# Attention and layer norm by token halves, v products in four column quadrants, four buffers aside, and maxima on the load queue

### Which function is being tuned?

```python
# x (8, 256, 512); H = 32 heads, hd = 16; M = 1792
q, k, v = ((x @ W.T + b).reshape(b_, l, 32, 16).transpose(0, 2, 1, 3) for W, b in ...)
scores = jnp.where(causal, einsum('bhqd,bhkd->bhqk', q, k) / 4, -inf)
o = einsum('bhqk,bhkd->bhqd', softmax(scores), v).transpose(0, 2, 1, 3).reshape(b_, l, 512) @ Wo.T + bo
x = layernorm(x + o)
Wg, Wu, Wd = (NF4_CODE[codes].reshape(-1, 64) * absmax[:, None] for each)
x = layernorm(x + (silu(x @ Wg.T) * (x @ Wu.T)) @ Wd.T)
```

### Which lines change?

1. Loads: the query and key weights come by feature tile (512 KB for both) rather than by matrix; code tiles are loaded earlier, since `w_rest` is filled in another order of slots; wo is loaded after the second half's maxima.
2. The maxima are turned so that one row of `max_rows` holds all 256 queries of a head, and are sent by SyncE in 2 DMAs for each half of the heads, where GpSimd had 4.
3. v is stored in blocks of 32 columns per head, with zeros in 16 of them. Two pairs that lie two apart are weighed together: four column quadrants of TensorE take four heads, and the sums come from products of `pt` with a matrix of zeros and ones into the other 256 columns of the same bank. ScalarE's copies of the sums are gone; the reciprocal reads PSUM and one multiply over 128 partitions takes the place of four over 32. `pt` has 4 buffers instead of 3.
4. The last feature tile of attention, output projection, residual, norm, transposition and the first two hidden tiles go by token halves of 128. The output projection writes 256 columns at a time.
5. In the feed-forward part `hid` has 4 buffers. The second token half's down products of the last four hidden tiles come last, in two column halves, behind the first half's last product.
6. Dequantisation has four buffers aside (`ASIDE`), and its steps have another order: the last bend of tile u - 1 follows the first of tile u. `FILLS` deals them out anew: 34 of the 70 ScalarE steps are ahead of the second token half's copy of `xt`, and 36 behind, where 29 and 41 were before.

```diff
-ASIDE = 2
+ASIDE = 4
...
-ACT_STEPS = [(0, 0), (1, 0), (0, 1), (0, 2), (0, 3)]
+def act_order():
+    steps = []
+    for u in range(MT):
+        steps += [(u, 0, 0)] + [(u - 1, 0, 3)] * (u > 0) + [(u, 0, 1), (u, 1, 0), (u, 0, 2)]
+    return steps + [(MT - 1, 0, 3)]
...
+        steps = [("codes", 0), ("codes", 1), ("codes", 2), *scales(0), ("codes", 3), *scales(1)]
+        steps += [("codes", u) for u in range(4, 7)]
+        for u in range(2, MT):
+            steps += scales(u) + [("codes", n) for n in (u + 5,) if n < MT]
...
-    'sp': [0, 0, 1, 0, 1, 5, 0, 35],
-    'act': [0, 0, 0, 0, 0, 0, 0, 2, 0, 2, 0, 2, 0, 1, 0, 1, 3, 4, 0, 0, 0, 0, 1, 0, 1, 0, 0, 0, 1, 0, 0, 0, 0, 1, 1,
-         0, 0, 1, 8, 0, 0, 2, 4, 4, 4, 4, 4, 4, 4, 4, 4, 3, 0, 0, 0],
...
+    'sp': [1, 1, 0, 0, 9, 0, 0, 31],
+    'act': [0, 0, 0, 0, 0, 1, 0, 2, 0, 2, 0, 2, 0, 2, 0, 2, 4, 4, 0, 0, 0, 1, 0, 0, 0, 1, 0, 1, 0, 1, 0, 1, 0, 7, 3,
+         0, 0, 3, 4, 3, 4, 3, 4, 3, 4, 3, 4, 1, 0, 0],
...
+            def load_maxima(half):
+                sp.wait_ge(rows_copied, half + 1)
+                sp.wait_ge(reduced, HALF * (half + 1))
+                for e in range(2):
+                    row = stack_q[64 * e + 3 * HD:64 * e + 3 * HD + 1, HALF * half:HALF * (half + 1)]
+                    sp.dma_start(row.bitcast(F32), max_rows[HALF * e:HALF * (e + 1), half].bitcast(F32)).then_inc(max_loaded[half], 16)
...
+            for f in range(1, KT):
+                sp.dma_start(wqk[:, f], w_qk[:, f]).then_inc(qk_loaded[f + 1], 16)
                 fill()
...
+            load_maxima(0)
             sp.wait_ge(v_summed, 2 * QT)
             sp.dma_start(bo[:], b_o.to_broadcast([P, D])).then_inc(bo_loaded, 16)
             fill()
+            load_maxima(1)
             sp.dma_start(y[:], x_tok).then_inc(tok_loaded, 16)
+            fill()
+            sp.dma_start(wo[:], w_vo[1]).then_inc(wo_loaded, 16)
...
+            def invert(f, tokens=slice(0, L)):
+                dve.wait_ge(pv_done, PAIRS // KT // DOUBLE * (f + 1))
...
+                nc.vector.reciprocal(inverses[:, f % 2, tokens],
+                                     ps_o[f % 2][:, L + tokens.start:L + tokens.stop]).then_inc(inverted, 1)
+            def normalise_heads(f, tokens=slice(0, L), part=0):
+                dve.wait_ge(inverted, f + part + 1)
+                nc.vector.tensor_tensor(at_t[:, f, tokens], ps_o[f % 2][:, tokens], inverses[:, f % 2, tokens],
+                                        ALU.mult).then_inc(at_done, 1)
...
+            def weigh(m):
+                f, c = divmod(m, DOUBLE)
+                pe.wait_ge(exp_done, DOUBLE * (m + 1))
...
+                for summing in range(2):
+                    for keys in range(2):
+                        for e in range(2):
+                            for a in range(2):
+                                quadrant = 2 * e + a
+                                left = ones[:, c] if summing else v[:, keys, 4 * f + quadrant, c]
+                                done = nc.tensor.matmul(ps_o[f % 2][QUAD * quadrant:QUAD * (quadrant + 1),
+                                                                    L * summing + P * keys:L * (summing + 1)], left,
+                                                        pt[:, (DOUBLE * m + a) % PTS, e, L * keys:L + P * keys],
+                                                        start=c + summing + keys == 0, stop=c + summing + keys == 3)
...
+            for t in range(QT):
+                for f in range(KT - 1):
+                    project_out(t, f)
+                pe.wait_ge(at_done, KT + t)
+                project_out(t, KT - 1)
+            keep_warm(WARM_NORM)
+            turn_normalised(0)
...
+            pe.wait_ge(xt_copied, 1)
+            gate_up(0, early)
+            gate_up(1, early, (0,))
+            turn_normalised(1)
+            gate_up(1, early, (1,))
+            pe.wait_ge(xt_copied, QT)
+            gate_up(0, late)
+            gate_up(1, late)
...
+            pe.wait_ge(hid_done, MT)
+            down(MT - 1).then_inc(added, 2)
+            for half in range(2):
+                for j in range(MT - LATE, MT):
+                    done = down_last(j, half)
+                done.then_inc(added, 1)
```

More of the change, by code:

```diff
@@ L28 @@
 SCORES = 3
-OGROUP = 2
-VW = P // 2 + HD
-WARM_START, WARM_NORM = 32, (48, 10, 16)
+DOUBLE = 2
+QUAD = P // 4
+PTS = 4
+BESIDE = (0, 2, 1, 3)
+WARM_START, WARM_NORM = 32, 12
 MASKED = -1.0e30
@@ L69, in __init__, with scales @@
         self.scales_loaded = [sem(f"scales_loaded{i}") for i in range(SCALES)]
-        self.bent = [sem(f"bent{chain}") for chain in range(2)]
+        self.bent_aside = [sem(f"bent_aside{i}") for i in range(ASIDE)]
+        self.bent_place = sem("bent_place")
         self.clamped = sem("clamped")
         self.joined, self.scaled, self.down_done = sem("joined"), sem("scaled"), sem("down_done")
-        self.projected = []
+        self.free = {}
     def loads(self):
[L76 to L79, removed]
+        def scales(u):
+            return [("scales", u, side) for side in range(2)]
+        steps = [("codes", 0), ("codes", 1), ("codes", 2), *scales(0), ("codes", 3), *scales(1)]
+        steps += [("codes", u) for u in range(4, 7)]
+        for u in range(2, MT):
+            steps += scales(u) + [("codes", n) for n in (u + 5,) if n < MT]
         return steps
     def steps(self, engine):
-        return [(u, *step) for u in range(MT) for step in {"act": ACT_STEPS, "dve": DVE_STEPS}[engine]]
+        return act_order() if engine == "act" else [(u, *step) for u in range(MT) for step in DVE_STEPS]
     def load(self, sp, kind, u, *side):
         if kind == "codes":
-            if u == FRESH:
-                for semaphore, value in self.projected:
-                    sp.wait_ge(semaphore, value)
+            for semaphore, value in self.free.get(u, ()):
+                sp.wait_ge(semaphore, value)
             sp.dma_start(self.tiles.whole(u).bitcast(I32), self.codes_in[u]).then_inc(self.loaded[u], 16)
@@ L100, in act_step @@
         to = weights if chain else aside
+        bent = self.bent_place if chain else self.bent_aside[u % ASIDE]
         if i == 0:
@@ L106, in act_step @@
         else:
-            act.wait_ge(self.bent[chain], len(BENDS[chain]) * u + i)
+            act.wait_ge(bent, len(BENDS[chain]) * (u // ASIDE) + i)
             source = to
@@ L110, in act_step @@
         self.nc.scalar.activation(to, source, ACT.Prelu, bias=bias, scale=scale,
-                                  alpha=slope).then_inc(self.bent[chain], 1)
+                                  alpha=slope).then_inc(bent, 1)
     def dve_step(self, dve, u, kind):
@@ L140, in whole @@
     def whole(self, tile):
-        return self.first[:, tile] if tile < FRESH else self.rest[:, tile - FRESH]
+        return self.first[:, tile] if tile < FRESH else self.rest[:, SLOTS[tile - FRESH]]
     def columns(self, tile, start, count):
@@ L164, in filler, with build @@
     return fill
-def build(nc, x_t, x_tok, w_t, b_qk, b_v, b_o, q_codes, absmax, out):
+def build(nc, x_t, x_tok, w_qk, w_vo, b_qk, b_v, b_o, q_codes, absmax, out):
     with ExitStack() as ctx:
@@ L184, in build @@
         warm = sb("warm", [P, P], BF16)
[L185 removed]
+        power = sb("power", [P, 1], F32)
         one_row = sb("one_row", [P, 1], F32)
@@ L209, in build @@
         silu_g = sb("silu_g", [P, 2, L], F32)
-        hid = sb("hid", [P, 2, L], F32)
-        sb("beside_stack", [P, 2 * PAIRS * L - 2 * KT * L - 4 * L], F32)
+        hid = sb("hid", [P, LATE, L], F32)
+        sb("beside_stack", [P, 2 * PAIRS * L - 2 * KT * L - (2 + LATE) * L], F32)
         with ExitStack() as projection:
             x_in = sb("x_in", [P, KT, L], F32, projection)
-            wqkv = [sb(f"w{name}", [P, KT, D], F32, projection) for name in "qkv"]
+            wqk = sb("wqk", [P, KT, 2, D], F32, projection)
+            wv = sb("wv", [P, KT, D], F32, projection)
             qk_hi = sb("qk_hi", [P, 2, KT, L], F32R, projection)
@@ L228, in build @@
         ps_x = [ps_pair[:, i] for i in range(2)]
-        ps_scores = [ps_s[0], ps_s[1], ps_pair]
+        ps_scores = [ps_pair, ps_s[0], ps_s[1]]
         x_loaded = [sem(f"x_loaded{half}") for half in range(2)]
-        w_first_loaded = [sem(f"w_first_loaded{half}") for half in range(2)]
-        wk_first_loaded = sem("wk_first_loaded")
+        qk_loaded = [sem(f"qk_loaded{n}") for n in range(KT + 1)]
         tok_loaded, bqk_loaded, bv_loaded, bo_loaded = (sem("tok_loaded"), sem("bqk_loaded"), sem("bv_loaded"),
@@ L237, in build @@
         warm_set = sem("warm_set")
-        w_loaded = [sem(f"w_loaded{i}") for i in range(4)]
+        wv_loaded, wo_loaded = sem("wv_loaded"), sem("wo_loaded")
         pool_set, ident_done, mask_done, ones_set = (sem("pool_set"), sem("ident_done"), sem("mask_done"),
@@ L338, in _ @@
             for t in range(QT):
[L339 to L344, removed]
-            def root(n):
[L348 to L361, removed]
```

(138 more changed lines are left out.)

205 lines of the change are left out of this document (92 added, 113 removed).

### Where does the old version spend its time?

The page is one execution under the profiler, slowest core; times in us unless marked ns, Lnnn a source line. Parts: engine busy times, 40 slices in busy tenths (PEclk is TensorE's granted clock), DMA queues, the critical chain, the costliest instruction groups (busy, mean ns, idle before and its releaser), DMA issues.

```text
span 183.7 us, 2324 instructions; the slowest of 8 cores (177.7 to 183.7 us)
## 1 busy us (share of the span) xinstructions
PE 162.0 (88%) x876; PEld 111.3 (61%) x876; DVE 121.2 (66%) x152; ACT 133.9 (73%) x139; POOL 18.2 (10%) x41
## 2 busy tenths in 40 slices
PE   7689999999797399993998999999999799989950
PEld 7478788844454155551457877777777577746720
DVE  6024779878999640659939894774945848649174
ACT  3125998699467865699994899999999999990000
POOL 6910000004090000000003000000000000000011
PEclk9999999999999855699699999999999999999998
DMA  4999999920799999900075089596786961600003
GB/s 127 231 276 309 259 278 205 190 74 4 183 243 186 183 183 190 178 38 0 0 178 165 4 213 292 191 254 195 224 205 197 232 195 32 171 2 2 0 4 114
DMA packets 8091, 28.50 MB, mean 155 GB/s; under 512 B 1232, under 2 KB 3344, under 8 KB 7824
## 3 DMA queue, kind: packets, MB, share of 16 engines
q1 hardware_dynamic: 7824, 28.32, 62.4%
q0 software_dynamic: 256, 0.03, 0.2%
HBM read 27.79 MB, written 0.52 MB: 154 GB/s over the span
## 4 chain that ended last, share of the span: by engine, by line
PE 36%; ACT 27%; DMA 12%; issue 10%; DVE 9%; SPq 2%; POOL 1%; POOLq 0%; DVEq 0%; ACTq 0%
ACT aside L110 20%; DMA stack_q<-max_rows 6%; DMA wk<-w_t 6%; PE ps_x L598 5%; PE ps_s L581 5%; ACT w_rest L110 5%; PE ps_s L718 4%; PE ps_x L581 4%; PE ps_s L636 3%; PE ps_o L688 3%; PE ps_o L614 3%; PE ps_s L640 3%; PE ps_o L744 3%; DVE red L500 2%; ACT silu_g L442 2%
## 5 line engine op out<-in xcount | busy, mean ns | idle before, releaser
L110 ACT ACTIVATE aside<-aside 128x1536 f32<-128x1536 f32 x42 | 62.1, 1478 | 0.6
L581 PE MATMUL ps_s<-xt,w_rest 128*128 128x256 f32 x176 | 39.8, 379 | 0.0
L581 PEld LDWEIGHTS ps_s<-xt,w_rest 128*128 128x128 f32 x176 | 33.4, 190 | 9.3 <-issue 5.1
L117 DVE TENSOR_SCALAR aside<-aside 128x1536 f32<-128x1536 f32 x14 | 13.4, 957 | 20.3 <-ACT aside L110 20.3
L744 PE MATMUL ps_o<-w_rest,hid 128*128 128x512 f32 x44 | 20.8, 599 | 2.2 <-DVE hid L565 2.2
L121 DVE SCALAR_TENSOR_TENSOR w_rest<-w_rest,aside 128x1536 f32<-128x1536 f32 x11 | 19.3, 1758 | 1.2
L126 DVE SCALAR_TENSOR_TENSOR w_rest<-w_rest,scales 128x1536 f32<-128x1536 f32 x11 | 19.3, 1754 | 0.2
L688 PE MATMUL ps_o<-pt,v 128*64 128x256 f32 (+1 forms) x128 | 16.9, 396 | 2.2 <-ACT pt L424 2.2
L110 ACT ACTIVATE aside<-w_rest 128x1536 f32<-128x1536 int32 x11 | 16.2, 1472 | 2.6 <-DMA w_rest<-q_codes 2.6
L110 ACT ACTIVATE w_rest<-w_rest 128x1536 f32<-128x1536 int32 x11 | 16.2, 1473 | 0.0
L688 PEld LDWEIGHTS ps_o<-pt,v 128*64 128x64 f32 x128 | 9.1, 160 | 10.0 <-issue 5.6
(11 more groups left out here) (78 smaller groups left out, 237.0 us busy)
## 6 DMA issues: line engine op xcount, KB each, us to landing
scales<-absmax SPq DMA_DIRECT2D x28, 384.0 KB, 5.9
w_rest<-q_codes SPq DMA_DIRECT2D x11, 768.0 KB, 7.8
w_first<-q_codes SPq DMA_DIRECT2D x3, 768.0 KB, 18.5
wv<-w_t SPq DMA_DIRECT2D x1, 1024.0 KB, 14.7
wo<-w_t SPq DMA_DIRECT2D x1, 1024.0 KB, 22.7
wq<-w_t SPq DMA_DIRECT2D x1, 768.0 KB, 7.9
wk<-w_t SPq DMA_DIRECT2D x1, 768.0 KB, 10.4
x_in<-x_t SPq DMA_DIRECT2D x2, 256.0 KB, 4.0
```

What stands on the lines that cost most here:

```text
L110: self.nc.scalar.activation(to, source, ACT.Prelu, bias=bias, scale=scale, alpha=slope).then_inc(self.bent[chain], 1)
L117: self.nc.vector.tensor_scalar(aside, aside, HIGH, LOW, ALU.min, ALU.max).then_inc(self.clamped, 1)
L581: done = nc.tensor.matmul(out, left, right, start=n == 0, stop=n == len(parts) - 1)
```

### How fast was the old version?

| | |
|---|---|
| time, median of 3 runs | 196.5 us (185.49 to 197.65) |
| the profiled execution | 185.49 us, span of its slowest core 183.7 us |
| spans of the 8 cores in it | 177.7 to 183.7 us |
| TensorE busy | 162.0 us (88%) |
| ScalarE busy | 133.9 us (73%) |
| VectorE busy | 121.2 us (66%) |
| attention's second pass begins, feed-forward products begin, end | 50.0, 101.7, 177.2 us |
| moved by DMA | 28.50 MB, mean 155 GB/s |

### Faster or slower?

The kernel now needs 7.9% less time.

The median went from 186.04 us to 173.38 us (12 runs of each). The ratio is 0.921, with a 95% interval of 0.9121 to 0.9298.

What follows compares the result with a forecast made beforehand. Stages have different limits; TensorE, busy 72.77 of 75.00 us, fills feed-forward, so gains come from starting it sooner. Five terms give 15.5 us, against about 2 us back: from 185.5 us to 172 us, range 164 to 183.

Steps and rivals of the forecast that it cites:

- feed-forward keeps its length: Feed-forward products: no product is taken out, so the stage stays at 73 to 75 us and the gain comes from starting sooner.
- the maxima 8 us: Second half's maxima in attention: loaded earlier they land in time, 3 us; with the gap closed the clock gives 5 us back.
- the sum copies: Between attention and feed-forward: the sum copies and extra multiplies go, counted within that part's 5 us.
- the part between attention and feed-forward: Copies and multiplies go, output projection overlaps normalisation, first products begin on half the tokens: 5 us.
- the give-back on ScalarE: Ahead of feed-forward: five more ScalarE steps of 1.47 us have to fit, about 2 us against the gain.
- the key weights: Start of the kernel: key weights, 10.44 us on the chain, come by feature tile and are waited for less, 1.5 us.
- the tail 1 us: End of the kernel: the first token half is normalised beside the last products, 1 us.
- the quadrants save TensorE nothing: Products with v: two pairs take four rounds of 256 or 128 columns as before, if all four quadrants run side by side.
- Its way to slower: Attention: quadrants overlap two at a time at half clock, double pair 6.2 instead of 3.1 us, near 197 us; slower 0.03.

### Why was the prediction right, and where its parts were wrong?

The prediction was 172 us with a range of 164 to 183, and 173.4 us was measured. Its argument, that feed-forward keeps its length and the gain comes from starting it sooner, is what happened. Several terms of its sum had the wrong size or place and cancelled, so that the number came this close is in part luck. In what follows a stage is the median over the eight cores of one profiled execution of each kernel, and the changed kernel's was one of its longer ones (175.38 us); the medians of stages need not add up.

- The main cause of the outcome: the feed-forward products begin at 85.9 us in place of 97.5 us and take 75.8 us as they had taken 75.6 us. Attention's second pass became shorter by 6.5 us, the part after it by 3.7 us, and the start contributed 0.8 us. With the maxima sent by GpSimd again, the sums copied by ScalarE again and the token halves undone in the middle (and four small multiplies that went with the copies), the feed-forward products began at 98.3 us and the kernel took 184.2 and 185.1 us, beside 186.2 us for the kernel before. In the changed kernel these three parts together are thus worth about the whole gain; one by one they cost 3.8, 4.7 and 6.0 us going by the ratios to the kernel before.
- What the remaining parts (the earlier loads, the four buffers aside, the order of the steps, the quadrants as such, the tail) are worth stays open. With the three undone, all eight cores waited 2.0 to 4.2 us for the maxima, where before only two had waited over 0.5 us. In turn two costs of the kernel before were gone: ScalarE's wait of 0.5 to 3.9 us for the codes of the fourth tile on seven cores, and a clock of 0.50 for about 3 to 6 us at the start of the second pass on four cores. The prediction had neither in its sum. No run undoes what removed them; that the earlier code loads removed the first is argued, as these codes are issued at 10.2 us in place of 47.1 us on the slowest cores.
- The prediction gave the maxima 8 us, 3 for the wait and 5 for the clock. The mechanism exists: with the maxima alone sent by GpSimd in the changed kernel, attention grew by 5.7 us with waits of 2.0 to 6.5 us and a clock of 0.77 to 0.91 from 52 to 70 us. Its size for the kernel before was wrong, as it read the slowest core as the rule. Before the change only two of eight cores waited more than 0.5 us for the maxima (3.0 and 1.7 us), and the clock fell behind that wait on these two alone; on four others it fell before any such wait, on one behind a wait of 2.5 us for an exponential, and on one not at all.
- It put the sum copies into the part after attention, together with the multiplies. Three of their four groups of 1.5 us stood between exponentials: with the copies back, attention alone grew by 4.1 us. This term, missing in attention, made up for what the maxima had too much.
- It gave the part between attention and feed-forward 5 us. It measured 3.7 us, and the token halves alone shortened it by 4.5 us (18.6 us without them, 14.1 us with them). What it fell short was held by VectorE, whose scaling steps ahead of the last two reciprocals waited up to 5.5 and 2.4 us for scales. The prediction had looked for the give-back on ScalarE (2 us); it came on VectorE and the loads.
- Those waits are no simple loss. With four of the steps placed later the first gate product came 5.4 us sooner, but feed-forward took 81.2 us and the last product ended at 162.3 us, as with them in place (162.0 us). In the profiled executions they work as a slack: with GpSimd's maxima the last product came 1.7 us later in the changed kernel and 5.7 us later in the one with the later steps. The times show less of it, 3.8 us (by the ratios) and 5.9 us (179.23 after 173.35 us).
- It gave the start 1.5 us for the key weights; the second pass begins at 48.8 us in place of 49.6 us, 0.8 us. It gave the tail 1 us; from the last product to the end it is 6.3 us on the slowest core, after 6.5 us, so about nothing.
- That the quadrants save TensorE nothing was nearly right: 1.44 us for two pairs, after 0.80 us for one, which over eight double pairs is 1.3 us. Its way to slower, quadrants only two at a time at half clock with 6.2 us for two pairs, did not come. The quadrants matter because the sums then lie on the same partitions as the values, where ScalarE need not move them.

### What carries over to other kernels?

Undo several parts together as well as one by one, and compare times over several runs and not one profile of each: from the profiles three parts seemed to cost 1.7, 2.3 and 3.4 us alone and 10.6 us together, while by the ratios they cost 3.8, 4.7 and 6.0 us, about the 14.7 us of the whole change. A part that is undone in the new kernel also need not cost what it cost in the old one: sent by GpSimd, the maxima were waited for on all eight cores there, and on two before. When all engines work in a fixed order, look for a wait that sits ahead of the critical step in that order, and before moving it ask whether the work behind it would only come due later. Before a small urgent transfer goes on the load queue, ask what the queue holds up while it waits: moved by itself it made the kernel before about 3% slower (ratio 1.0315, 1.0184 to 1.0447), as a tile's codes were issued 6.9 us later.

### What was not expected of the hardware?

A load of 384 KB of scales, 6.0 us in the median, took 20.14 us when issued behind x, wo, other scales and a tile of codes, with the DMA engines at a share of 1.01 and 217 GB/s from 59.4 to 79.6 us. And two DMAs of 8 KB sent from GpSimd while the load queue was full came late on every core (TensorE waited 2.0 to 6.5 us), while none waited when SyncE issued them ahead of those loads; whether the order or the queue decides was not tried apart. The Trainium skill's "DMA: Bandwidth & Descriptors", in Queues, rings and completion order, says that each DMA engine takes turns between its queues packet by packet; the late landings agree with sharing of that kind, but no run here shows the turns themselves.
